# Reordering one attention transposition and deepening a weight ring in a fused transformer block

## What was changed

Three edits. In attention the transposes of alphaA are emitted after the second half of the product with u and after the quantization slot behind it, instead of before both. In the MLP, wfcst has four buffers, loaded three tiles ahead. To make room, the output has one staging buffer instead of two, and the bias row is loaded into the first row of x1blk, so that the first load of x1blk waits for the two matmuls that read the bias row.

```diff
--- before.py
+++ after.py
@@ -1168,14 +1168,14 @@
                 out=s.lcolv[:, lb + 3:lb + 4], in_=s.lcolv[:, lb + 2:lb + 3]),
                 waits=[("v", t_l)], inc="v")
             st["linv"] = t_linv
-            tA, evA = emit_trans(0, ic, s.alphaA, t_rs, "v")
-            st["transA_done"] = tA
             pump1()
             if ic > 0:
                 self._emit_pv(ic - 1, st, emit_trans, part=1)
+            pump1()
+            tA, evA = emit_trans(0, ic, s.alphaA, t_rs, "v")
+            st["transA_done"] = tA
             st["alphaT_ev"] = evA
             st["_ic_linv"] = t_linv
-            pump1()
         self._emit_pv(NQT - 1, st, emit_trans, part=0)
         self._emit_pv(NQT - 1, st, emit_trans, part=1)
         while qslot_next[0] < 70:
@@ -1253,10 +1253,10 @@
         x1blk = sbf("x1blk", [128, 4096], F32)
         bpjgb = sbf("bpjgb", [128, 1024], F32)
         bfcT = sbf("bfcT_sb", [16, 4096], BF16)
-        wfcst = [sbf("wfcst%d" % i, [128, 1024], BF16) for i in range(2)]
+        wfcst = [sbf("wfcst%d" % i, [128, 1024], BF16) for i in range(4)]
         xnb2 = sbf("xnb2", [128, 1024], BF16)
-        outb = [sbf("outb%d" % i, [128, 1024], F32) for i in range(2)]
-        rowp = sbf("rowp", [1, 1024], F32)
+        outb = [sbf("outb0", [128, 1024], F32)]
+        rowp = x1blk
 
         c5 = self.t_ph5
         bar6 = [(k, c5.get(k, 0)) for k in ("d_x1", "d_pc0", "d_pc1", "d_q0", "d_q1",
@@ -1272,7 +1272,8 @@
                 waits=bar6, inc="d_wpj")
         t_bfcT = em("sync", lambda e: e.dma_start(out=bfcT[:], in_=s.bfcT_hbm),
                     waits=bar6 + [("d_lr1", self.cnt["d_lr1"])], inc="d_bfc")
-        t_rp = em("sync", lambda e: e.dma_start(out=rowp[:], in_=s.bpjrow_hbm),
+        t_rp = em("sync", lambda e: e.dma_start(out=rowp[0:1, 0:1024],
+                                                in_=s.bpjrow_hbm),
                   waits=bar6 + [("d_bpr", self.cnt["d_bpr"])], inc="d_rp")
         t_bcmm = None
         for hh in range(2):
@@ -1293,8 +1294,8 @@
         t_x1blk = [c5["v"]] * 4
         t_lora1_mm = c5["t"]
         t_lora1p_mm = c5["t"]
-        t_wf = [0, 0]
-        t_wf_mm = [c5["t"], c5["t"]]
+        t_wf = [0, 0, 0, 0]
+        t_wf_mm = [c5["t"], c5["t"], c5["t"], c5["t"]]
         t_out = [0, 0]
         t_outv = [c5["v"], c5["v"]]
         pE_free = [c5["s"]] * 4
@@ -1303,10 +1304,12 @@
         for tb in range(4):
             t_xd = []
             for tt in range(4):
+                w_extra = [("t", t_bcmm)] if (tb == 0 and tt == 0) else []
                 t_xd.append(em("sync", lambda e, tb=tb, tt=tt: e.dma_start(
                     out=x1blk[:, tt * 1024:(tt + 1) * 1024],
                     in_=s.x1_hbm[tb * 512 + tt * 128:tb * 512 + (tt + 1) * 128, :]),
-                    waits=[("v", t_x1blk[tt]), ("d_x1", c5["d_x1"])], inc="d_xb"))
+                    waits=[("v", t_x1blk[tt]), ("d_x1", c5["d_x1"])] + w_extra,
+                    inc="d_xb"))
             t_xd_all = t_xd[-1]
             for tt in range(4):
                 kt = tb * 4 + tt
@@ -1383,11 +1386,18 @@
                       waits=[("t", t_mm)], inc="v")
             pE_free_v[0] = t_l1
             for oc in range(32):
-                p = oc % 2
-                t_wd = em("sync", lambda e, oc=oc, p=p: e.dma_start(
-                    out=wfcst[p][:], in_=s.wfcq_hbm[oc]),
-                    waits=[("t", t_wf_mm[p])], inc="d_wf%d" % p)
-                t_wf[p] = t_wd
+                p = oc % 4
+                if oc == 0:
+                    for pf in range(3):
+                        t_wf[pf] = em("sync", lambda e, pf=pf: e.dma_start(
+                            out=wfcst[pf][:], in_=s.wfcq_hbm[pf]),
+                            waits=[("t", t_wf_mm[pf])], inc="d_wf%d" % pf)
+                if oc + 3 < 32:
+                    pn = (oc + 3) % 4
+                    t_wf[pn] = em("sync", lambda e, oc=oc, pn=pn: e.dma_start(
+                        out=wfcst[pn][:], in_=s.wfcq_hbm[oc + 3]),
+                        waits=[("t", t_wf_mm[pn])], inc="d_wf%d" % pn)
+                t_wd = t_wf[p]
                 sl = oc % 4
                 t_mm = None
                 for ic in range(NCH):
@@ -1405,7 +1415,7 @@
                     rhs=s.lora1[:],
                     start=False, stop=True),
                     waits=[("v", t_l1), ("d_bfc", t_bfcT)], inc="t")
-                t_wf_mm[p] = t_mm
+                t_wf_mm[oc % 4] = t_mm
                 pE_free[sl] = em("scalar", lambda e, oc=oc, sl=sl: e.activation(
                     out=hid[:, oc * 512:(oc + 1) * 512],
                     in_=s.pE[:, sl * 512:(sl + 1) * 512], func=AF.Gelu,
@@ -1429,7 +1439,7 @@
                        waits=[("t", t_mm)], inc="v")
             pE_free_v[1] = t_l1p
             for tt in range(4):
-                po = tt % 2
+                po = 0
                 t_mm = None
                 for vc in range(2):
                     for hc in range(32):
```

## The computation

```python
h = _layernorm(x, axis=-1) * (1 + ca) + sa
x = x + ga * _L0_attn_ref(h, Wk, Wq, Wv, Wa, Wb)   # softmax(q @ (k Wa^T)^T) @ u, one head of 1024
h = _layernorm(x, axis=-1) * (1 + cb) + sb
x = x + gb * _L0_ffn_ref(h, ...)                   # 1024 -> 4096, gelu, 4096 -> 1024
# both MLP weights W:
scale = max(abs(W)) / 127
wq = clip(round(W / scale), -128, 127) * scale
```

## The kernel as it stood

| what | before |
|---|---|
| time, median of 2 (lowest to highest) | 3210.44 us (3208.33 to 3212.55) |
| the profiled execution: its own time | 3211.67 us |
| its span on the slowest core | 3210.1 us |
| PE / DVE / ACT / POOL busy | 54% / 31% / 24% / 14% |
| chain that ended last: PE / DMA / DVE / issue / ACT / POOL | 35% / 23% / 15% / 12% / 9% / 3% |
| granted TensorE clock, mean of the cores | 0.765 to 0.767 |
| attention loop, where it ends | about 2340 us |
| first MLP group starts | 2444 us |

### One profiled run, no edit

How to read it: one execution, slowest core, us unless ns; L and a number is a source line. 1 busy time by engine, 2 the same in 40 slices (tenths; PEclk the granted TensorE clock), 3 DMA queues, 4 the chain that set the end, 5 groups by cost and what they waited for, 6 DMA issues and landing times.

```text
span 3210.1 us, 24979 instructions; the slowest of 8 cores (3192.9 to 3210.1 us)
## 1 busy us (share of the span) xinstructions
PE 1732.0 (54%) x7994; PEld 765.9 (24%) x7994; DVE 1002.4 (31%) x1773; ACT 763.4 (24%) x1325; POOL 433.8 (14%) x585
## 2 busy tenths in 40 slices
PE   4520040436666464556564555655525858858588
PEld 1110010112222221222232222222212323323233
DVE  3410343434444543343344443344411020110201
ACT  2310101032222322322333333233303122031220
POOL 0001121213333101111111112112200000000000
PEclk9855575758778777777777777777767979979799
DMA  4500424232222211111112212112241113111130
GB/s 149 167 6 17 135 85 134 82 102 71 67 69 69 75 44 36 62 69 59 56 63 72 72 59 69 56 56 68 70 165 50 62 46 99 59 51 61 46 98 27
DMA packets 92297, 233.40 MB, mean 73 GB/s; under 512 B 25380, under 2 KB 25509, under 8 KB 92152
## 3 DMA queue, kind: packets, MB, share of 16 engines
q1 hardware_dynamic: 65000, 160.33, 15.7%
q0 software_dynamic: 27168, 71.47, 6.3%
HBM read 193.85 MB, written 37.88 MB: 72 GB/s over the span
## 4 chain that ended last, share of the span: by engine, by line
PE 35%; DMA 23%; DVE 15%; issue 12%; ACT 9%; POOL 3%; SPq 1%; DVEq 1%; ACTq 0%; POOLq 0%
PE pO L1436 7%; PE pE L1394 5%; DMA amst<-wfc_in 5%; PE pO L1198 5%; PE pE L1101 5%; DMA wfcst<-wfcq_sc 4%; PE pE L1126 4%; DMA amst<-wpj_in 3%; ACT h_stage L729 3%; DVE qkf L960 2%; DMA wm<-wmod_in 2%; POOL qt L936 2%; DMA q_stg<-q_sc 2%; DVE amx L621 2%; PE pE L742 2%
## 5 line engine op out<-in xcount | busy, mean ns | idle before, releaser
L1101 PE MATMUL pE<-ak_fm,q_stg 128*128 128x512 bf16 x512 | 144.7, 453 | 267.0 <-DMA q_stg<-q_sc 250.1
L1394 PE MATMUL pE<-h,wfcst 128*128 128x512 bf16 x1024 | 251.7, 390 | 54.3 <-DMA wfcst<-wfcq_sc 42.0
L936 POOL TENSOR_TENSOR qt<-qt,qkf 128x1024 f32<-128x1024 f32 x64 | 149.9, 2342 | 949.0 <-ACT qkf L930 943.9
L1436 PE MATMUL pO<-wpj_sb,hid 128*128 128x512 bf16 x1024 | 226.4, 379 | 15.8 <-DVE outb L1452 12.0
L930 ACT ACTIVATE qkf<-qki 128x512 f32<-128x512 int32 x128 | 80.7, 631 | 343.5 <-DVE qki L927 343.5
L1198 PE MATMUL pO<-u_tm,alphaT 128*128 128x512 bf16 x512 | 148.8, 462 | 22.3 <-DVE alphaT L1077 22.3
L621 DVE TENSOR_REDUCE amx<-amst 128x1 f32<-128x256 f32 x256 | 106.8, 417 | 172.6 <-DMA amst<-wfc_in 99.2
L742 PE MATMUL pE<-h_stage,wkaT 128*128 128x512 bf16 x512 | 128.6, 418 | 30.3 <-ACT h_stage L729 30.3
L1409 ACT ACTIVATE hid<-pE,bfc_col 128x512 bf16<-128x512 f32 x128 | 88.0, 688 | 235.7 <-PE pE L1402 235.6
L1101 PEld LDWEIGHTS pE<-ak_fm,q_stg 128*128 128x128 bf16 x512 | 56.6, 113 | 350.0 <-issue 311.6
L1394 PEld LDWEIGHTS pE<-h,wfcst 128*128 128x128 bf16 x1024 | 92.6, 99 | 187.3 <-issue 100.5
(11 more groups left out here) (187 smaller groups left out, 2610.7 us busy)
## 6 DMA issues: line engine op xcount, KB each, us to landing
wfcst<-wfcq_sc SPq DMA_DIRECT2D x128, 256.0 KB, 2.6
wm<-wmod_in SPq DMA_DIRECT2D x32, 768.0 KB, 4.6
x_st<-x_in SPq DMA_DIRECT2D x48, 512.0 KB, 3.4
amst<-wfc_in POOLq DMA_DIRECT2D x128, 128.0 KB, 2.5
amst<-wpj_in POOLq DMA_DIRECT2D x128, 128.0 KB, 2.4
wst<-wfc_in SPq DMA_DIRECT2D x32, 512.0 KB, 3.3
wst<-wpj_in SPq DMA_DIRECT2D x32, 512.0 KB, 4.1
wfcq_sc<-qbf POOLq DMA_DIRECT2D x32, 256.0 KB, 2.3
```

The source lines that it names most:

```text
L936: t_dd = em("gpsimd", lambda e, qt=qt, qkf=qkf: e.tensor_tensor(out=qt[:], in0=qt[:], in1=qkf[:], op=OP.subtract), waits=[("s", t_kf)], in ...
L1101: t_eA = em("tensor", lambda e, oc=oc, jb=jb, p=p: e.matmul(out=s.pE[:, jb * 512:(jb + 1) * 512], lhsT=s.q_stage[p][:, oc * 128:(oc + 1) * ...
L1394: t_mm = em("tensor", lambda e, ic=ic, oc=oc, p=p, sl=sl: e.matmul(out=s.pE[:, sl * 512:(sl + 1) * 512], lhsT=wfcst[p][:, ic * 128:(ic + 1 ...
L1436: t_mm = em("tensor", lambda e, tt=tt, vc=vc, hc=hc: e.matmul(out=s.pO[:, vc * 512:(vc + 1) * 512], lhsT=hid[:, hc * 512 + tt * 128:hc * 5 ...
```

## Timing with the edit

The kernel now needs 2.7% less time.

The changed kernel takes 3128.35 us in the median of 11 runs. Against the kernel before on the same chip the ratio is 0.9726, 95% interval 0.9695 to 0.9757: 2.7% faster. (Some executions of both kernels ran disturbed and lie up to 6% higher; ratios leave them out.) The two other chips that ran the experiments took about 3225 us for the kernel before, so kernels are compared by ratio or by stage.

A forecast was written before the change was run, and what follows sets the result against it. Attention was taken as bound by the serial quantization slots and the query load behind them, not matmuls; the MLP's first product waited for wfcst. Sum: 3210 - 37 - 42 + 5 = 3136 us, range 3105 to 3172.

The forecast's parts named there:

- The weight stream: MLP's first product: waits 42.0 us for wfcst in all; loads three tiles ahead hold 2.22 us a group, 42 us less.
- Attention: Attention tiles: transposes and evacuations of alphaA behind two slots start the slot chain about 2.3 us earlier, 16 x 2.3 = 37 us.
- the filled bubble: Attention, TensorE idle time filled by the second half of the product: worth no time itself, TensorE waits longer for the query load.
- The entry: Entry of the MLP: first x1blk load waits for the bias row to land and be multiplied, one more DMA trip, 5 us.
- The single output buffer: MLP output staging: the one buffer is free again long before the next row tile and costs nothing.
- The rival in the forecast: Attention: late alphaA work delays the third slot's L960, attention returns nothing, 37 us left, 3173 us; chance of within 2%: 0.36.

## Review

### Why the prediction was right, and where its terms were off

The kernel became 2.7% faster, 3128 us where 3136 was forecast. The main cause is the MLP's weight stream: with loads issued early enough, the first product takes 70.3 instead of 84.3 us in each of four blocks (55.8 us), and with the MLP's edits alone the kernel took 0.982 of its time before. The second cause is the new order on VectorE in attention, 27 us over 15 tiles (33.7 on another chip), a ratio of 0.990 by itself. Against them stand 5.5 us at the entry of the MLP.

**The weight stream: mechanism right, term mis-sized (42 us forecast, 56 measured).** Before, a load was issued when the group two before its own ended, so it had one group's time, 2.15 us, to land. Its trip took 2.6 us in the middle. With loads two tiles ahead the product already ran at full pace (70.0 us a block); three ahead gave the same. The Trainium skill, page "DMA: Bandwidth & Descriptors", section "Anatomy of one DMA — SWDGE (gpsimd) path", gives about 2.0 us plus the bytes over 436 GB/s, which is an estimate of 2.6 us for 256 KB; the trace's 2.6 us agree, though these loads are issued by the sync engine and that section is on the other path.

The forecast took the 42.0 us that the profile books to these loads as all there was to gain. That number is idle time of the matmul engine with this releaser alone. The better row was the pace: in the trace of the kernel before, groups started 2.69 us apart in the mean (slowest core), after the change 2.17 on the same core, and 124 intervals times 0.52 us are 64 us there. The two traces of that core say where they lie:

- 50.6 us are idle time between the last matmul of a group and the first of the next: the 42.0 us, another 6.4 us that are booked to ScalarE, at seven places, and vanished too when loads came early, and small rests.
- 7.2 us more are lost between groups, 6 of them as overlap of matmuls that the waits broke. Normally the next group starts 317 ns after the start of a group's last matmul, which takes 385 ns; where TensorE waits, the 0.07 us between these two show as busy and are lost as well, at 85 places.
- 6.9 us are groups that ran slower inside. Three of them stand in the middle of a block, behind waits of 1.75 and 2.08 us: their matmuls start about 427 ns apart, as at 1.2 GHz, instead of 216 (32 in 6.92 us, the 2.4 GHz level), and the granted clock fell. Here is the third, with the group after it (start us, us, what, idle us before it), and the window around it, with the granted clock, 0.61, third from the end:

```profile
2918.61 3.35 PE L1394 MATMUL pE<-h,wfcst 128*128 128x512 bf16 x8 [2.08 <-DMA wfcst<-wfcq_sc]
...
2922.39 1.90 PE L1394 MATMUL pE<-h,wfcst 128*128 128x512 bf16 x8
```

```profile
2918.00:2922.00 4.00, 3.38 (x9) 1.09 (x9) 0.00 (x0) 0.00 (x0) 0.00 (x0) 0.61 0.15 52
```

Over the eight cores 13 groups in the middle of a block ran partly at the half pace in the kernel before, 24 with the attention order alone, and none in any run with the early loads. Most of the rest of the 6.9 us lies at the starts of blocks, where the pace differs from core to core in both kernels. The Trainium skill, page "TensorE: Matmul & The Clock Gate", sections "Single matmul latency" and "Back-to-back issue gap", has formulas that make an estimate of 379 ns for one matmul of 512 columns at the full clock and of about 216 ns for the isolated gap between two; the traces agree (379 and 216 ns). The second section also gives about 131 ns for a sustained stream, which no trace here shows: 32 in a row are 216 ns apart.

**Attention: mechanism right, 2.3 us a tile forecast, 1.8 measured (2.2 on another chip).** The forecast said that the tile's pace is set by three quantization slots (rounds of the weight quantization that is woven into attention) in series over VectorE, ScalarE and GpSimd, behind which the query load stands on the sync queue, and that the change only starts that chain earlier (it now starts 1.3 us after the rescale, before it was 3.5). Two runs test it from both sides. With TensorE's wait for the rescale put back and VectorE's order kept, 15 tiles took 1015 us, so 19 of the 27 us stayed (25 of 33.7 against the old order on the chip where this ran). With that wait filled but the combining steps (they add the finished product to the block's input) and the evacuations of the transposes from PSUM put ahead of the slots, they took 1057 us, 17.5 more than with the old order on the same chip. So the gain is VectorE's order, not TensorE's filled time. Where the forecast said that the filled bubble is worth nothing by itself, it is nearly so: 8.4 us over 15 tiles, because the late product's combining steps delayed the second slot by 0.55 us.

The size failed on what comes after the load. Means over tiles 1 to 13 and all cores: the query load is issued 22.34 instead of 24.74 us after the rescale, 2.40 us earlier, but from the start of the query product to the next rescale it takes 41.12 instead of 40.64 us. TensorE's pace takes nearly all of that half microsecond: from its first to its last matmul the query product takes 8.91 instead of 8.70 us, with 11.0 instead of 9.8 of 32 matmuls at the pace of the lower level (427 ns apart, 1.2 GHz, against 216 ns at 2.4), and the product with u after it 9.18 instead of 8.97 us, with 11.9 instead of 11.1. The first of these two counts is less sure than the second: with the old order beside the new MLP, on another chip, they were 10.5 and 10.9. In one tile of the changed kernel, windows of 10 us show the granted clock ahead of the query product (window, busy us and count of PE, PEld, DVE, ACT, POOL, then PEclk, DMA share, GB/s):

```profile
1800.00:1810.00 10.00, 1.82 (x20) 1.15 (x18) 6.08 (x9) 4.45 (x6) 3.36 (x3) 0.82 0.22 77
1810.00:1820.00 10.00, 1.87 (x16) 1.63 (x16) 6.23 (x9) 4.97 (x6) 2.87 (x2) 0.50 0.38 134
1820.00:1830.00 10.00, 4.48 (x11) 1.66 (x12) 3.94 (x6) 4.99 (x6) 2.83 (x2) 0.50 0.31 105
1830.00:1840.00 10.00, 5.80 (x38) 2.98 (x36) 4.89 (x4) 1.16 (x2) 0.00 (x0) 0.99 0.05 10
```

The product with u ends at 1801 and the query product starts at 1825.5; between them TensorE has only 32 short transposes, and the granted clock falls to 0.50. Why the half pace lasts about one matmul longer than before was not taken apart.

**The entry: 5 us forecast, 5.5 measured.** The first x1blk load waited for the bias row, which queues behind 8 MB of weights, and for the two matmuls that read it. With the row in a tile of its own the entry took 102.9 us again. The attention order has no part in it: alone, it left the entry at 102.2 us. The forecast reckoned one more DMA trip by the 4.12 us of the query load, and that this comes near is luck in part. In the medians of the cores the first of these loads is issued 61.9 instead of 48.3 us after the last combining step of attention, 13.7 us later, and the last lands at 70.2 instead of 64.6: before the change they queued behind the weights as well, so that only 5.6 us of the delay remain.

**The single output buffer** was forecast to cost nothing, and the second product takes 72.9 us a block in both kernels.

**The rival in the forecast**, that the late evacuations of alphaA hold up the third slot and give the whole attention gain back (3173 us), did not come: the third slot starts 20.6 instead of 23.0 us after the rescale. The total came within 8 us of the forecast in part by luck: two errors of size, 14 us too little in the MLP and some 10 us too much in attention, partly cancelled. By the stages the gain is 77.6 us where 74 were forecast; the other 4 us or so are within the scatter of the executions, which took 3125 to 3139 us after the change.

### What to carry to other kernels

When several engines work in series beside TensorE, look for the chain that releases the next load and order the one engine that all share, here VectorE, so that the chain's first step comes first and everything else falls into its waits; whether TensorE looks busier is no measure. For a streamed operand compare the trip of a load with the time of the groups between its issue and its use: a lead of two groups (4.3 us against 2.6) was enough, and a third bought nothing. To size what a late load costs, take the spacing of the groups before and the spacing where none is late; the idle time booked to the load was a quarter to a third too small, since the waits also broke the overlap of matmuls and, at some places, were followed by groups at half the pace.

### What the runs showed that had not been expected

- The idle time before a group can double while the kernel gets faster: TensorE stood idle 205.5 us before the alphaA transposes in the changed kernel and 96.8 us before, because they moved into time that TensorE had to spend waiting anyway.
- A shorter idle time right before the query product (8.0 instead of 16.7 us in the mean) did not let it start at a faster pace: 11.0 instead of 9.8 matmuls ran at the half pace. In the tile shown above 16 transposes of 128 columns, from 1815.6 to 1817.4, did not bring the granted clock up, which was 0.50 from 1810 to 1830.
- Late weight loads cost pace as well as idle time: in the two runs with the late loads 13 and 24 groups in the middle of a block ran partly at half the pace, in the six with early loads none.
